# Turning most of the late query tiles' probabilities outside TensorE

**Trace summary.** How to read it: one execution, slowest core, us unless ns; L and a number is a source line. 1 busy time by engine, 2 the same in 40 slices (tenths; PEclk the granted TensorE clock), 3 DMA queues, 4 the chain that set the end, 5 groups by cost and what they waited for, 6 DMA issues and landing times.

```text
span 1520.5 us, 30162 instructions
## 1 busy us (share of the span) xinstructions
PE 1505.6 (99%) x10811; PEld 1390.4 (91%) x10811; DVE 1302.8 (86%) x3037; ACT 1156.0 (76%) x3017; POOL 367.5 (24%) x502
## 2 busy tenths in 40 slices
PE   8999999999999999999999999999999999999998
PEld 6889999999999999999999999999999999999998
DVE  8999888888998898878799898877879988897888
ACT  4777777768888778777888777777788877768775
POOL 6544443330322111111032221111103231011010
PEclk9999999999999999999999999999999999999999
DMA  5511110002111011111122010101022110101013
GB/s 169 168 58 36 40 47 24 32 29 80 60 61 49 18 61 39 48 31 40 56 74 77 22 49 12 50 29 39 8 87 74 61 50 16 45 22 32 8 50 125
DMA packets 45125, 78.83 MB, mean 52 GB/s; under 512 B 4784, under 2 KB 30896, under 8 KB 44784
## 3 DMA queue, kind: packets, MB, share of 16 engines
q1 hardware_dynamic: 41232, 66.65, 13.8%
q0 software_dynamic: 3744, 10.26, 1.9%
HBM read 58.25 MB, written 24.72 MB: 55 GB/s over the span
## 4 chain that ended last, share of the span: by engine, by line
PE 83%; DVE 9%; issue 3%; ACT 3%; DMA 1%; POOL 0%; SPq 0%; DVEq 0%; ACTq 0%; POOLq 0%
PE bank L1273 43%; PE o_bank L1273 22%; PE pt_bank L1352 14%; DVE pT_lo L1197 2%; PE bank L1330 2%; PE bank L1373 2%; ACT probs L898 1%; DVE neg_chunk_max L1183 1%; DVE bank L1180 1%; DVE t_same L1147 1%; ACT pT_hi L917 1%; PE bank L1394 1%; DVE t_same L1143 0%; ACT gate L908 0%; DVE sumsq L1115 0%
## 5 line engine op out<-in xcount | busy, mean ns | idle before, releaser
L898 ACT ACTIVATE probs<-bank,neg_max 128x512 f32<-128x512 f32 (+3 forms) x640 | 396.5, 629 | 91.6 <-DVE neg_max L1190 51.4
L1197 DVE TENSOR_TENSOR pT_lo<-pt_bank,pT_hi 128x512 fp32r<-128x512 f32 (+1 forms) x576 | 368.5, 654 | 91.3 <-ACT pT_hi L917 88.4
L917 ACT ACTIVATE pT_hi<-pt_bank 128x512 fp32r<-128x512 f32 (+1 forms) x576 | 324.0, 577 | 137.2 <-PE pt_bank L1352 98.9
L1273 PE MATMUL o_bank<-pT_hi,v_hi 128*128 128x256 f32 x1088 | 328.3, 302 | 0.8 <-DVE pT_lo L1197 0.4
L1352 PE MATMUL pt_bank<-ident_rows,probs 128*128 128x128 f32 x2176 | 310.8, 273 | 0.7 <-DVE pT_lo L1197 0.2
L1273 PE MATMUL o_bank<-pT_hi,v_lo 128*128 128x256 f32 x1088 | 307.3, 282 | 0.0
L1273 PE MATMUL o_bank<-pT_lo,v_hi 128*128 128x256 f32 x1088 | 306.6, 282 | 0.0
L1183 DVE TENSOR_REDUCE neg_chunk_max<-bank 128x1 f32<-128x512 f32 (+1 forms) x384 | 242.6, 649 | 41.7 <-PE bank L1273 40.7
L1352 PEld LDWEIGHTS pt_bank<-ident_rows,probs 128*128 128x128 f32 x2176 | 252.6, 140 | 21.8 <-DVE pT_lo L1197 2.9
L1273 PE MATMUL bank<-kT_hi,qT_hi 128*128 128x512 f32 (+3 forms) x640 | 242.8, 379 | 0.2
L1273 PE MATMUL bank<-kT_lo,qT_hi 128*128 128x512 f32 (+3 forms) x640 | 231.2, 361 | 0.0
(11 more groups left out here) (169 smaller groups left out, 2879.4 us busy)
## 6 DMA issues: line engine op xcount, KB each, us to landing
norm_rows<-kept_tables SPq DMA_DIRECT2D x24, 384.0 KB, 3.2
made_tables<-kept_tables SPq DMA_DIRECT2D x24, 384.0 KB, 3.2
kept_tables<-made_tables SPq DMA_DIRECT2D x16, 384.0 KB, 2.5
rows<-xs SPq DMA_DIRECT2D x23, 258.0 KB, 2.7
expert_raw<-in_w_fc SPq DMA_DIRECT2D x23, 256.0 KB, 3.0
expert_raw<-in_w_proj SPq DMA_DIRECT2D x23, 256.0 KB, 2.7
xs<-in_x_fill SPq DMA_DIRECT2D x11, 516.0 KB, 5.6
w_raw<-in_w_in SPq DMA_DIRECT2D x7, 640.0 KB, 4.1
```

Of the source, the lines that this page charges most:

```text
L898: act.activation(probs[:, u, h % 2, first:first + width], bank("scores", g, t, h, c)[:, 0:width], ACT.Exp, bias=neg_max[:, u, h % 2:h % 2 ...
L917: act.activation(pT_hi[:, n % PT_RING, 0:width], pt_bank[n % 2][:, 0:width], ACT.Copy)\
L1197: dve.tensor_tensor(pT_lo[:, n % PT_RING, 0:width], pt_bank[n % 2][:, 0:width], pT_hi[:, n % PT_RING, 0:width].bitcast(F32), ALU.subtract) ...
L1273: ins = pe.matmul(out_ap, s, m, start=(start and done == 1), stop=(stop and done == last))
```

**Old kernel.**

| | before |
|---|---|
| median of 3 executions, us | 1522.09 (1521.92 to 1522.57) |
| span of the profiled execution, us | 1520.5 |
| TensorE matmul busy, us | 1505.6 (99%) |
| VectorE busy, us | 1302.8 (86%) |
| ScalarE busy, us | 1156.0 (76%) |
| GpSimd busy, us | 367.5 (24%) |
| moved by DMA, MB | 78.83 |

**Task.**

```python
xn = _layernorm(x)                                   # x: 1 x 2048 x 256, f32
qkv = xn @ w_qkv.T                                   # 16 heads of 128, 4 key/value heads
q, gate, k, v = ...
q, k = _rope(_layernorm(q, ...)), _rope(_layernorm(k, ...))
scores = jnp.einsum('bhqd,bhkd->bhqk', q, k) / math.sqrt(D)      # k, v repeated for 4 heads each
scores = jnp.where(causal[None, None], scores, -jnp.inf)
attn = jax.nn.softmax(scores, axis=-1)
out = jnp.einsum('bhqk,bhkd->bhqd', attn, v)
out = (out * jax.nn.sigmoid(gate)) @ w_o.T
# a mixture of experts on the same xn: 8 experts of 256 x 256 x 256, the best two per token
h = jnp.square(jax.nn.relu(jnp.einsum('nc,ecd->ned', x_flat, w_fc)))
ffn = jnp.einsum('nec,ne->nc', jnp.einsum('ned,edc->nec', h, w_proj), w_tok)
return x + out + ffn
```

**Modification.** The key tiles of a query tile are taken in units of 4. In tiles 8 to 11 the first two units, in tiles 12 to 15 the first three, take a new way for each pair of heads: VectorE turns each 32x32 square of 128x512 probabilities (`fold`, once a head), the result goes to device memory (`spill`) and comes back with its blocks of 32 partitions rearranged (`fetch`), in 3 landing places (2 in the first group). ScalarE copies the high part (`d_hi`), GpSimd subtracts the low part (`d_lo`), two key tiles at a time, and TensorE multiplies with the values from there (`pvd`). The other key tiles, and all of tiles 0 to 7, are turned by TensorE as before. The gate projection has its weights as the stationary side and two tiles of x as the moving one, so that it comes out turned; `GT` and `gate_scale` go. The reciprocal sums go through device memory to all partitions, GpSimd multiplies the output with them (`o_scale`), and VectorE's `og` adds 1 to the tanh and multiplies. To make room, the turned x is stored once and fetched again for groups 1 to 3, two tiles at a time. All of ORDERS and BANKS are new. The scatter's waits and the DMA scratch size are changed as well.

```diff
+UNIT = 4
+UNITS = {t: t // UNIT for t in range(8, T)}
+FOLD_SLOTS, LAND_SLOTS, HI_SLOTS, KEPT_UNITS = 3, 3, 2, 8
+FIRST_SLOTS = 2
...
+def units_of(t):
+
+    return UNITS.get(t, 0)
+
+
+def turned_steps(t):
+
+    return range(2 * units_of(t), (t + 2) // 2)
+
+
+def value_step(g, t, p, tile):
+
+    k = tile // UNIT
+    return ("pvd", g, t, p, k, tile % UNIT // 2) if k < units_of(t) else ("pv", g, t, p, tile // 2)
...
+            for q in range(HG // 2 if t % 2 == 0 else 0):
+                add('pe G', ('G', g, t, q))
+                add('act gate', ('tanh', g, t, q))
...
-            add('act gate', ('tanh', g, t))
             add('dve gate', ('inv', g, t))
-            add('act gate', ('gate_scale', g, t))
+            add('sp inv', ('inv_store', g, t))
+            add('sp inv', ('inv_load', g, t))
...
+                for k in range(units_of(t)):
+                    for hh in range(2):
+                        add('dve fold', ('fold', g, t, p, k, hh))
+                    add('sp spill', ('spill', g, t, p, k))
+                    add('sp fetch', ('fetch', g, t, p, k))
+                    for half in range(2):
+                        add('act D', ('d_hi', g, t, p, k, half))
+                        add('pool D', ('d_lo', g, t, p, k, half))
+                        add('pe PVD', ('pvd', g, t, p, k, half))
+                for i in turned_steps(t):
...
+                elif kind == "inv_store":
+                    g, t = a
+                    w.wait_ge(inv_done, g * T + t + 1)
+                    sp.dma_start(kept_inv[g * T + t], row_inv[:, t % 2, :]).then_inc(inv_kept[t % 2], 16)
+                elif kind == "inv_load":
+                    g, t = a
+                    n = g * T + t
+                    w.wait_ge(inv_kept[t % 2], 16 * (n // 2 + 1))
+
+                    w.wait_ge(o_scaled, n)
+                    sp.dma_start(inv_rows[:], kept_inv[n].rearrange("s h -> (s h)").partition_broadcast(P))\
+                        .then_inc(inv_back[t % 2], 16)
...
+                elif kind == "xT_load":
+                    g, t = a
+                    w.wait_ge(xT_kept, 16 * len(X_PARTS))
+
+                    g1, t1 = tile_before(g, t, 4)
+                    wait_filled(w, [(kind, g1, t2) for kind in ("Q", "KV") for t2 in (t1, t1 + 1)]
+                                + [("G", g1, t1, q) for q in range(HG // 2)])
+                    first = xT_tile(t, g)
+                    sp.dma_start(xT[:, first:first + 2].bitcast(F32).rearrange("p t a c s -> p t (a c s)"),
+                                 kept_xT[t:t + 2].rearrange("t p n -> p t n")).then_inc(xT_back[t // 2 % 2], 16)
...
+                elif kind == "spill":
+                    n, slot = unit_number[a], fold_slot[a]
+                    w.wait_ge(fold_done, 2 * n + 2)
+                    if n >= KEPT_UNITS:
+
+                        old = units[n - KEPT_UNITS]
+                        w.wait_ge(fetched[land_slot[old]], 16 * (land_use[old] + 1))
+                    sp.dma_start(kept_units[n % KEPT_UNITS], folded[:, fold_places[slot]].rearrange("p j b h c -> p (j b h c)"))\
+                        .then_inc(spilled[slot], 16)
+                elif kind == "fetch":
+                    n, slot, before = unit_number[a], land_slot[a], land_before[a]
+                    w.wait_ge(spilled[fold_slot[a]], 16 * (fold_use[a] + 1))
+                    if before is not None:
+
+                        w.wait_ge(pvd_done, number["pvd", *before, 1])
+                    kept = kept_units[n % KEPT_UNITS].rearrange("p n -> (p n)").rearrange("(i k n) -> k i n", i=4, k=P)
+                    sp.dma_start(folded[:, land_places[slot]].rearrange("p i b h c -> p i (b h c)"), kept)\
+                        .then_inc(fetched[slot], 16)
...
+                elif kind == "o_scale":
+                    g, t, p, cols = out_part(a)
+                    n = g * T + t
+                    w.wait_ge(inv_back[t % 2], 16 * (n // 2 + 1))
+                    w.wait_ge(o_copied, 2 * n + (2 if p is None else p + 1))
+                    o = per_head(oT[:, t % 2, cols])
+                    pool.tensor_tensor(o, o, spread_inv(t, cols), ALU.mult).then_inc(o_scaled, 1)
+                elif kind == "d_lo":
+                    half, slot = a[4], land_places[land_slot[a[:4]]]
+                    m = number[step]
+                    w.wait_ge(d_hi_done, m)
+                    pool.tensor_tensor(halved(landed_lo[:, slot], half), halved(folded[:, slot], half),
+                                       dT_hi[:, m % HI_SLOTS].bitcast(F32).rearrange("p i b h c -> p i (b h c)"),
+                                       ALU.subtract).then_inc(d_lo_done, 1)
...
-                elif kind == "gate_scale":
-                    g, t = a
-                    n = g * T + t
-                    w.wait_ge(inv_done, n + 1)
-                    w.wait_ge(gate_done, n + 1)
-                    for h in range(HG):
-                        gh, inv = gate[:, t % 2, h * D:(h + 1) * D], row_inv[:, h:h + 1]
-                        ins = act.activation(gh, gh, ACT.Identity, bias=inv, scale=inv)
-                    ins.then_inc(gated, 1)
...
+                elif kind == "d_hi":
+                    half, slot = a[4], land_slot[a[:4]]
+                    m = number[step]
+                    w.wait_ge(fetched[slot], 16 * (land_use[a[:4]] + 1))
+
+                    w.wait_ge(pvd_done, m - HI_SLOTS)
+                    act.activation(dT_hi[:, m % HI_SLOTS].rearrange("p i b h c -> p i (b h c)"),
+                                   halved(folded[:, land_places[slot]], half), ACT.Copy).then_inc(d_hi_done, 1)
...
+                elif kind == "fold":
+                    g, t, p, k, hh = a
+                    slot = fold_slot[a[:4]]
+                    wait_filled(w, x_read(8 if g == 0 else 12))
+                    w.wait_ge(xT_kept, 16 * len(X_PARTS))
+                    w.wait_ge(exp_done, number["exp", g, t, 2 * p + hh, chunk_at(t, UNIT * k + UNIT - 1)])
+                    w.wait_ge(spilled[slot], 16 * fold_use[a[:4]])
+                    dve.transpose(folded[:, fold_places[slot], :, :, hh, :],
+                                  probs[:, p, hh, k * UNIT * P:(k + 1) * UNIT * P]
+                                  .rearrange("p (b r j) -> p j b r", b=UNIT, j=4)).then_inc(fold_done, 1)
...
+                    w.wait_ge(gate_done, 2 * (n // 2) + 2)
+                    w.wait_ge(o_scaled, n + 1 + (p or 0))
+                    o = per_head(oT[:, t % 2, cols])
+                    turned = gate[:, t // 2 % 2, cols.start // P:cols.stop // P, t % 2 * P:(t % 2 + 1) * P]
+                    dve.scalar_tensor_tensor(o, turned, 1.0, o, ALU.add, ALU.mult).then_inc(og_done, 1)
...
+                elif kind == "G":
+                    g, t, q = a
+                    tiles = slice(xT_tile(t, g), xT_tile(t, g) + 2)
+                    w.wait_ge(wg_lo_done, 2 * g + 2)
+                    wait_x(w, g, t + 1)
+                    for hh in range(2):
+                        cols = slice(GATE_AT + (2 * q + hh) * D, GATE_AT + (2 * q + hh + 1) * D)
+                        ins = three(bank("G", g, t, q)[:, hh * 2 * P:(hh + 1) * 2 * P],
+                                    [(w_hi[:, c, cols], w_lo[:, c, cols]) for c in range(CT)],
+                                    [(xT_hi[:, tiles, c, :], xT_lo[:, tiles, c, :]) for c in range(CT)])
+                    ins.then_inc(filled, 1)
...
-                elif kind == "GT":
-                    g, t = a
-                    w.wait_ge(gated, g * T + t + 1)
-                    for h in range(HG):
-                        ins = pe.transpose(bank("GT", g, t)[:, h * P:(h + 1) * P],
-                                           gate[:, t % 2, h * D:(h + 1) * D], ident_f[:])
-                    ins.then_inc(filled, 1)
...
+                elif kind == "pvd":
+                    g, t, p, k, half = a
+                    m, slot = number[step], land_places[land_slot[a[:4]]]
+                    w.wait_ge(d_lo_done, m)
+                    wait_half_free(w, g, t, p)
+                    tiles = range(UNIT * k + 2 * half, UNIT * k + 2 * half + 2)
+                    w.wait_ge(v_lo_done, g * T + tiles[-1] + 1)
+                    for j in tiles:
+                        ins = three(o_bank[:, 256 * p:256 * p + 256].rearrange("p (h i c) -> p h i c", h=2, i=4),
+                                    [(v_hi[:, j, :], v_lo[:, j, :])],
+                                    [(dT_hi[:, m % HI_SLOTS, :, j % 2].rearrange("p i h c -> p h i c"),
+                                      landed_lo[:, slot, :, j % UNIT].rearrange("p i h c -> p h i c"))],
+                                    start=(step in first_values and j == tiles[0]),
+                                    stop=(step in last_values and j == tiles[-1]))
+                    ins.then_inc(pvd_done, 1)
```

(123 more changed lines are left out.)

239 lines of the change are left out of this document (137 added, 102 removed).

**Effect.** New time over old: 1.1026, so slower.

The changed kernel takes 1676.55 us (median of 4, 1672.75 to 1687.42), the kernel before, timed beside it, 1522.01. The ratio is 1.1026, 95% interval 1.0988 to 1.1064: 10% slower, 154.5 us. The profiled execution of it has a span of 1671.0 us.

What follows compares the result with a forecast made beforehand. TensorE, busy 1505.6 of 1520.5 us, was taken as the bound; less 169 us it keeps about 1340 us, plus 15 us as before and 30 us of new waiting: 1385 us, range 1350 to 1430.

Steps and rivals of the forecast that it cites:

- 1536 transposes fewer give back 169 us of TensorE: On TensorE: 1280 transposes of key tiles and 256 of the gate go, 0.11 us each, giving back 169 us.
- the values' products stay at 0.12 us: On TensorE: the products with the values keep 0.12 us each, so they add nothing.
- the way to the other side: On TensorE: 1920 values' products at 0.24 us through 32-column runs, 230 us back, kernel near 1600 us; chance of slower 0.06.
- the square turns are as long as the subtractions they replace: On VectorE: 320 square turns of 512 columns replace 320 equally long subtractions, so it keeps about 1290 us.
- GpSimd gets 840 us and is no bound: On GpSimd: 367.5 us plus 394 for 320 subtractions (1.23 each) and 79 for 64 scalings, some 840, no bound.
- VectorE keeps about 1290 us and stands close behind TensorE at 1340, with 30 us of new waiting: VectorE at about 1290 us is next after TensorE's 1340; late squares leave TensorE gaps, 30 us of new waiting.
- three landing places hide the latency of the trip through device memory: On the spill and fetch: 168 MB over 160 units, near 180 GB/s; three landing places should hide the latency.

**Why the prediction was wrong.**

The forecast was 1385 us; the kernel takes 1676.55 us, 154.5 us more than the 1522.01 before it. The main cause is VectorE, whose busy time rose from 1302.8 to 1546.4 us. It became the bound, and two added works did most of that. First, GpSimd's 320 subtractions of the low part make VectorE's instructions with two inputs in SBUF (the on-chip memory other than the PSUM banks) wait: with these subtractions cut to 64 of 512 columns, and that low part left out, the kernel took 1569.46 us, 107 us less, and VectorE's busy time fell by 108.6 us with no instruction of its own changed. The shorter way to TensorE in that kernel may have given a part of the 107 us. Second, the 320 square turns (transposes of each 32x32 square of 128x512 probabilities) read every fourth column: with only the read changed, to runs of 32 adjacent columns, one execution took 1612.91 us, 64 us less. With the subtractions cut and the turns at half width together the kernel took 1497.69 us, 25 us faster than before. It leaves out part of the work, so it shows that these two works decide whether the change gains or loses, and not what a whole kernel without their extra cost would take.

Point by point:

- *That 1536 transposes fewer give back 169 us of TensorE.* Held for TensorE's work. Each product's usual distance to the next start, summed over all products, fell by about 163 us. But the time wasn't TensorE's any more. Its busy time fell by 66 us only, as its records stretch over waits and part of the time ran at the lower level of the granted clock, 1.2 of 2.4 GHz: 95.6 us of the span after, 3.4 before. Products of 256 columns started 0.213 us apart there and 0.120 us at the full level, so by an estimate from these two it cost some 42 us of TensorE's time. The time at that level goes along with TensorE's idle time: 95.6 us with 232 us idle, 25 us with 107 us idle in the kernel with turns and subtractions both cut, 3.4 us with 15 us idle before the change.
- *That the values' products stay at 0.12 us*, though their moving side comes in runs of 32 columns; the way to the other side was that they take 0.24 us each and the kernel 1600 us. They stayed, 0.118 to 0.120 us; so the slower ending that I named was not the one that came.
- *That the square turns are as long as the subtractions they replace.* This step failed. A turn took 1095 ns where the subtraction took 684; in a row of four it took 4.11 us, 1.03 each, against 0.60 from start to start for a subtraction: by estimate 0.43 x 320 = 138 us on VectorE. With adjacent columns read, in runs of 32, it took 696 ns. I read the diff's rearrangement as free, though a step of 4 elements in the innermost place was plain in it. The Trainium skill's page "SBUF — State Buffer", section "Specifications (TRN2)", says that on-chip memory is organised in lines of 16 bytes, and that full bandwidth wants two or more hits in a line. Every fourth element of 4 bytes is one hit a line. The runs agree: 1095 ns with that read, 696 without, and no difference between runs of 32 on both sides and whole rows (695 ns).
- *That GpSimd gets 840 us and is no bound.* The size was near (905.0 us; a subtraction 1.34 us, forecast 1.23), the conclusion failed: the forecast put nothing for what GpSimd's work does to VectorE. The part of VectorE's instructions above their usual length went from 20.9 to 156.6 us, and fell to 54.0 when the subtractions shrank. With shapes kept apart it is 147.5 us, of which 102.9 lie beside GpSimd's new subtractions and 23.0 beside its new scaling of the output, which no run took away. The Trainium skill's page "SBUF — State Buffer", section "Who interferes with whom", states the rule: a VectorE instruction with two inputs in SBUF contends with a GpSimd instruction that reads it, whoever issues first gets the shared pair of ports for its whole instruction and the other blocks, and one with at most one input doesn't contend (outside the two-port modes). The trace agrees for the most part: an addition of two inputs took 1.40 us instead of 0.82 and ended after GpSimd's; the turns, with one input, kept 1095 ns whether GpSimd subtracted 512 columns or 64; 127.7 of the 147.5 us are in instructions with two inputs in SBUF, and 19.5 us in small scalings and casts with one. In 7 of the 169 cases in which a VectorE instruction ran over 0.2 us too long, a GpSimd instruction that started after it still went first.
- *That VectorE keeps about 1290 us and stands close behind TensorE at 1340, with 30 us of new waiting.* It got 1546.4 us, mostly from the two steps above. That VectorE was next to become the bound was right, but between its 1290 us and the forecast 1385 there was room for 95 us, and it got 256 more. The kernel ended 292 us over the forecast, more than the 161 beyond that room: VectorE is busy 93% of the span, not all of it, as it and TensorE now also wait for each other.
- *That three landing places hide the latency of the trip through device memory.* Missed in small. With turns and subtractions both cut, all transfers held 19% of the chain of waits (the trip's two legs 9% of it), and with 64 KB instead of 512 KB in each leg the time fell by another 35 us. In the changed kernel itself all transfers held 4%.

With the trip cut as well the kernel took 1462.34 us, 77 us above the forecast 1385, and why stays open. There TensorE was busy 1379.4 us, 39 over the forecast's 1340, and idle for 79 us of the span where the forecast had 45. Whether the new fixed orders, the extra waits of the gate and of the reciprocal sums, or VectorE's remaining load (90%) hold it wasn't tried.

**What to carry to other kernels.**

Before work moves off a full engine, cost it on the engine that is next, with that engine's own durations for the very access pattern: a step of 16 bytes in the innermost place made a turn 1.57 times as long. Work given to an idle GpSimd was not free for VectorE: count which VectorE instructions have both inputs in SBUF, and expect them to wait for GpSimd's long ones. A busy share of 86% on the second engine left 218 us of a span of 1520.5 us, less in the shorter span that was forecast; this change put 244 us more there.

**What was not expected of the hardware.**

- A square turn of 128x512 f32 took 1095 ns reading every fourth column and 696 ns reading runs of 32 adjacent columns; runs of 32 or whole rows on both sides made no difference (696 and 695 ns). Half the columns with the step took 626 ns.
- VectorE instructions of 0.35 us took up to 3.35 us in the kernel with GpSimd's subtractions of 1.3 us, and up to 1.68 us with those cut to 64 columns, with their median at 346 and 347 ns. The longest, from 1142.20 to 1145.55 us, lay beside three GpSimd instructions back to back: an indirect transfer's issue (1141.33 to 1142.82) and two subtractions, both of which started after it. They show as busy, not as idle, so the list of waits doesn't tell of them; the maximum beside the median does.
- The products kept 0.12 us with a moving side in runs of 32 columns.
- At 1/8 of the size (64 KB in pieces of 128 bytes for 512 KB in pieces of 4 KB or 1 KB) a leg of the trip still took 2.1 to 2.3 us against 4.7, in the kernel with turns and subtractions both cut.
